# Transposed scores in three PSUM banks, the four maxima of a step through one

## What was changed

The transposed scores take banks 2, 3 and 5 in turn over the whole run of places, so that each waits for the exponential three places back. All four groups of maxima of a step go through bank 6, at places 9, 11, 13 and 15, and each waits until ScalarE has copied the one before; the copies of the first three stand one place after their group, at places 10, 12 and 14, and that of the fourth stays at place 0 of the next step. The first group waits as well until the piece that used bank 6 in this step has been read. The sums of the last step, which use bank 5, wait for the last exponential instead of the last copy.

```diff
+        T_BANKS = (2, 3, 5)
+        MAXIMA_AT = (9, 11, 13, 15)
...
-                past(pe, ex_done, STEP * k + n - 1)
-                o = bank[2 + n % 2][:, :]
+                past(pe, ex_done, STEP * k + n + 1 - len(T_BANKS))
+                o = bank[T_BANKS[(STEP * k + n) % len(T_BANKS)]][:, :]
...
                 pe.wait_ge(mrow_done, k + 1)
-                if j < 2:
-                    past(pe, q2_done, HG * (k - 1) + j + 3)
-                    if k:
-                        wait_for_reader(pe, k - 1, 1)
-                else:
-                    pe.wait_ge(q2_done, HG * k + j - 1)
+                past(pe, q2_done, HG * k + j)
+                if j == 0 and k:
+                    wait_for_reader(pe, k - 1, 1)
                 for t in range(TT):
-                    last = nc.tensor.matmul(bank[5 + j % 2][R_MAX:R_KPOS, t * P:(t + 1) * P], mrows[:, k % 2, t, j, :],
+                    last = nc.tensor.matmul(bank[6][R_MAX:R_KPOS, t * P:(t + 1) * P], mrows[:, k % 2, t, j, :],
...
                 pe.wait_ge(os_done, k + 1)
-                pe.wait_ge(q2_done, HG * STEPS)
+                pe.wait_ge(ex_done, STEP * STEPS)
...
-                    if n in (11, 12, 14, 15) and k + 1 < STEPS:
-                        maxima(k + 1, (11, 12, 14, 15).index(n))
+                    if n in MAXIMA_AT and k + 1 < STEPS:
+                        maxima(k + 1, MAXIMA_AT.index(n))
...
-                nc.scalar.activation(qk[R_MAX:R_KPOS, 0, k % G, j, :], bank[5 + j % 2][R_MAX:R_KPOS, :], ACT.Copy).then_inc(q2_done, 1)
+                nc.scalar.activation(qk[R_MAX:R_KPOS, 0, k % G, j, :], bank[6][R_MAX:R_KPOS, :], ACT.Copy).then_inc(q2_done, 1)
...
-                nc.scalar.activation(pe_[:, j, (TT * k + t) % 3, :], bank[2 + n % 2][:, :], ACT.Exp,
+                nc.scalar.activation(pe_[:, j, (TT * k + t) % 3, :], bank[T_BANKS[(STEP * k + n) % len(T_BANKS)]][:, :], ACT.Exp,
...
-                    if n in (12, 13) and k + 1 < STEPS:
-                        keep_maxima(k + 1, n - 12)
-                    if n == 15 and k + 1 < STEPS:
-                        keep_maxima(k + 1, 2)
+                    if n - 1 in MAXIMA_AT and k + 1 < STEPS:
+                        keep_maxima(k + 1, MAXIMA_AT.index(n - 1))
```

## What the kernel has to compute

```python
Q = (query @ W_q.T).reshape(b, q_len, NUM_HEADS, HEAD_DIM).transpose(0, 2, 1, 3)
...
scores = jnp.einsum('bhqd,bhkd->bhqk', Q, K) * scale
dist = (query_pos[:, :, None] - key_pos[:, None, :]).astype(scores.dtype)
bias = -_slopes(NUM_HEADS)[None, :, None, None] * dist[:, None, :, :]
scores = scores + bias
scores = jnp.where(mask[:, None, :, :] == 0, -jnp.inf, scores)
m = jnp.max(scores, axis=-1, keepdims=True)
e = jnp.exp(scores - m)
attn = e / (1.0 + jnp.sum(e, axis=-1, keepdims=True))
out = jnp.einsum('bhqk,bhkd->bhqd', attn, V)
```

## Where the time went without the edit

| | before |
|---|---|
| time, median of 3 runs (lowest to highest) | 1397.92 us (1396.99 to 1399.13) |
| time of the profiled execution | 1398.97 us |
| its span in the profile | 1397.2 us |
| TensorE (PE) busy | 1118.1 us, 80% |
| VectorE (DVE) busy | 893.7 us, 64% |
| ScalarE (ACT) busy | 682.7 us, 49% |
| GpSimd (POOL) busy | 595.5 us, 43% |
| transposed scores, L845 and L847 | 99.1 us, 256 matmuls, and 85.7 us, 224 recorded |
| plain scores, L833 | 99.6 us, 256 matmuls |
| exponentials, L1187 | 150.8 us, 256 |
| row maxima, L1601 | 173.0 us, 256 |

### Its profile

The page is one execution under the profiler, slowest core; times in us unless marked ns, Lnnn a source line. Parts: engine busy times, 40 slices in busy tenths (PEclk is TensorE's granted clock), DMA queues, the critical chain, the costliest instruction groups (busy, mean ns, idle before and its releaser), DMA issues.

```text
span 1397.2 us, 17492 instructions
## 1 busy us (share of the span) xinstructions
PE 1118.1 (80%) x5042; PEld 617.6 (44%) x5075; DVE 893.7 (64%) x1414; ACT 682.7 (49%) x1190; POOL 595.5 (43%) x334
## 2 busy tenths in 40 slices
PE   6765177778887878887999999999921999999990
PEld 1221033343343333344333434443611999999980
DVE  4888699999998989976766766764230233222325
ACT  2555456546645744633666556666310443444422
POOL 1112598997987988943405023000045112111112
PEclk8887599998999999998999999999965999999995
DMA  5700110300300200027444344120872111111104
GB/s 172 207 1 1 72 69 1 120 6 11 120 0 15 90 30 15 0 85 232 132 119 152 91 139 147 50 60 16 292 273 90 35 38 34 34 37 38 38 23 184
DMA packets 68964, 114.15 MB, mean 82 GB/s; under 512 B 12170, under 2 KB 48970, under 8 KB 66602
## 3 DMA queue, kind: packets, MB, share of 16 engines
q1 hardware_dynamic: 57530, 98.01, 21.6%
q0 software_dynamic: 3408, 9.33, 1.9%
q10 hardware_dynamic: 7976, 6.21, 1.4%
HBM read 83.99 MB, written 31.71 MB: 83 GB/s over the span
## 4 chain that ended last, share of the span: by engine, by line
PE 49%; POOL 14%; issue 12%; DVE 7%; DMA 3%; ACT 3%; ACTq 1%; POOLq 0%; another core or an unknown queue 0%; DVEq 0%; SPq 0%
PE bank L1019 10%; POOL arena L1352 10%; PE bank L1030 10%; PE bank L845 4%; PE bank L749 4%; PE bank L858 4%; PE bank L833 4%; PE bank L847 3%; POOL sorted_x L1427 2%; DVE arena L1524 2%; PE bank L816 2%; PE bank L800 2%; DVE arena L1566 2%; POOL arena L1345 1%; PE bank L872 1%
## 5 line engine op out<-in xcount | busy, mean ns | idle before, releaser
L1352 POOL TENSOR_TENSOR arena<-arena 128x1024 f32<-128x1024 f32 x128 | 297.2, 2354 | 2.5 <-POOL arena L1345 2.2
L1524 DVE TENSOR_TENSOR_SCAN arena<-bank,arena 128x1024 f32<-128x1024 f32 x128 | 290.6, 2280 | 9.0 <-ACT bank L1139 8.6
L749 PE MATMUL bank<-arena,cst 128*128 128x512 f32 x512 | 250.6, 624 | 2.3 <-DVE arena L1548 1.9
L1139 ACT ACTIVATE bank<-arena 128x511 f32 (+1 forms) x256 | 166.0, 681 | 145.3 <-DVE arena L1524 144.9
L1601 DVE CUSTOM_DVE_ANT_0 arena<-bank,arena 128x512 bf16<-128x512 f32 x256 | 173.0, 689 | 94.3 <-PE bank L833 93.3
L1187 ACT ACTIVATE arena<-bank 128x512 f32<-128x512 f32 x256 | 150.8, 598 | 116.4 <-PE bank L847 85.9
L1282 ACT ACTIVATE arena<-bank,arena 128x128 f32<-128x128 f32 x312 | 89.2, 370 | 178.7 <-PE bank L1019 178.7
L725 PE MATMUL bank<-arena,onehot 96*128 (+1 forms) x256 | 82.7, 406 | 109.8 <-DVE arena L1566 96.6
L1433 POOL DMA_INDIRECT results<-arena,place_of x39 | 53.7, 1377 | 237.7 <-DVE arena L1801 237.7
L749 PEld LDWEIGHTS bank<-arena,cst 128*128 128x128 f32 x512 | 101.4, 200 | 104.7 <-issue 85.5
L1019 PE MATMUL bank<-arena 128*128 128x128 f32 x1248 | 147.0, 276 | 0.1
(11 more groups left out here) (183 smaller groups left out, 1457.2 us busy)
## 6 DMA issues: line engine op xcount, KB each, us to landing
arena<-b_rows SPq DMA_DIRECT2D x16, 1024.0 KB, 4.8
arena<-in_we SPq DMA_DIRECT2D x16, 1024.0 KB, 13.0
arena<-oper SPq DMA_DIRECT2D x31, 448.0 KB, 5.2
oper<-arena SPq DMA_DIRECT2D x84, 128.0 KB, 1.9
arena<-sorted_x SPq DMA_DIRECT2D x39, 128.5 KB
arena<-in_mask SPq DMA_DIRECT2D x4, 1024.0 KB, 6.4
arena<-in_maskT SPq DMA_DIRECT2D x4, 1024.0 KB, 5.6
arena<-results SPq DMA_DIRECT2D x8, 512.0 KB, 6.6
```

The source lines that it names most:

```text
L749: last = nc.tensor.matmul(ybank, ident, hs[:, u % RH, j, :], start=q == 0 and j == 0, stop=q == NQ - 1 and j == QN - 1)
L1139: last = nc.scalar.activation(dA[:, u % RA, j, 1:], delta[:, c, tok(b, L - 1, 1)], ACT.Exp, scale=A_neg[:, c, n:n + 1])
L1352: nc.gpsimd.tensor_tensor(hs[:, u % RH], dx[:, c % 2:c % 2 + 1, :].broadcast_to([P, QN, L]), Ball[:, q * QN:(q + 1) * QN, :], ALU.mult).th ...
L1524: nc.vector.tensor_tensor_scan(h, banks[:, u % RA * QN * L:(u % RA + 1) * QN * L], h, 0.0, ALU.mult, ALU.add).then_inc(scan_done, 1)
```

## A guess before measuring

The prediction took TensorE to set the pace of the cross-attention stage. From 1397.9 us it took 7 for the third bank and added 12 for the one bank of the maxima, making 1403; it predicted 1402 us, between 1393 and 1409.

## On the chip

New time over old: 1.0057, so slower.

| | before | after |
|---|---|---|
| time, median of 5 runs (lowest to highest) | 1397.92 us (1395.06 to 1399.31) | 1405.14 us (1404.48 to 1406.49) |
| ratio, 95% interval | | 1.0057 (1.0043 to 1.0071) |
| span of the profiled execution | 1397.2 us | 1403.3 us |
| first to last transposed score, from the trace | 659.0 to 982.7 us, 323.7 us | 660.0 to 988.7 us, 328.7 us |

The kernel is slower by 7.2 us of the medians. In the profiles the span grew by 6.1 us, 5.0 of them between the first and the last transposed score; the other 1.0 us was there when the first one began. The granted clock of TensorE between these two is 0.99 in both profiles. In the kernel after, L847 and L849 are the transposed scores, L835 the plain ones, L871 the maxima, L860 the values, L1186 the exponentials, L1180 the copies of the maxima, L1598 the row maxima and L1591 VectorE's reading of a piece.

The account below looks back on a forecast made before the run.

Parts of the forecast that it names:

- What bounds the stage: Cross-attention, 659 to 983 us: TensorE sets the pace, busy 29.83 of 30 us in 860:890, against ACT's 17.45 us.
- The wait at place 15: Maxima at place 15 wait for ACT's copy behind place 14's exponential: 0.48 us in 15 steps, 7.2 us.
- The waits at places 11, 9 and 13: Place 11 waits in five steps, 2.5 us; VectorE's reads of bank 6 at 9 and ACT's copies at 13, 2 us.
- the two waits for the store of the inverses: Score waits of 1.46 and 1.92 us while ACT stands for that store; nothing given back, place 13's maxima need a later copy.
- The sum of the loss: Waits added by putting all maxima through one bank, at places 15, 11, 9 and 13: about 12 us.
- The gain of the third bank: Transposed scores wait for the exponential three slots back, not two: 4.0 us of seven waits plus 3 estimated, about 7 us.
- an estimate for hidden ones: Parts of transposed scores' waits that hide under the tail of a matmul, put at 3 us of gain.
- The total: Whole kernel: 1397.9 - 7 + 12 = 1403, predicted 1402 us; chance of slower 0.50.
- The strongest case the other way: Hidden waits larger, ACT's lag around the sums absorbed, place 15 waits in VectorE's slack: 1390 us; chance of faster 0.22.

## Looking back

### Why the prediction was right on the time and wrong on the size of both terms

**The main cause.** The change made the kernel slower (1397.92 to 1405.14 us, ratio 1.0057) because all four groups of maxima of a step share one PSUM bank, two places apart, and TensorE, which sets the pace of the stage, stands at a group until ScalarE has copied the one before. The trace shows 14.4 us of such idle time in 21 waits, where the kernel before had none. With one bank for the maxima and no third bank for the scores the kernel took 1406.42 us, so that half alone makes the loss. With the same places, but the maxima in two banks in turn, it took 1396.70 us, which can't be told from before; the two differ in the banks of the maxima alone, and by 9.7 us. With the third bank kept and only the maxima of place 13 sent to another bank, which frees places 13 and 15 of those waits, it took 1395.71 us.

**What bounds the stage: right.** The prediction took TensorE as the engine that sets the pace and looked only at where its queue stands still. ScalarE had the same work after as before (682.4 and 682.7 us) and stood idle longer ahead of its exponentials (121.8 us against 116.4).

**The wait at place 15: right in kind and size.** The step was that the loop through a score, its exponential and the copy behind it is longer than TensorE's other work between two groups, by 0.48 us in each of 15 steps, 7.2 us. The trace has 0.52 us in most steps and 7.2 us in all, in 13 steps. In the other two TensorE had just waited at place 13, and ScalarE had the time. That the totals agree to the tenth is luck: fewer waits, each somewhat longer.

**The waits at places 11, 9 and 13: right in kind.** Place 11 was put at 2.5 us in five steps and shows 3.3 in six; places 9 and 13 were put at 2 us together. Place 9 shows 1.6 us for VectorE's reads of bank 6. At place 13 the two waits for the store of the inverses did not shrink, as forecast: they were 1.46 and 1.92 us at a score before and are 1.85 and 2.02 us at the maxima after, 0.5 us more. Where the maxima of place 13 had another bank, the three banks brought them down: the transposed scores then waited 0.9 us in all for exponentials.

**The sum of the loss: too large.** The prediction put it at 12 us, and the idle time at the maxima, less what stood at the scores in the same two steps, is close to that: 12.6 us. But one bank and the new places, without the third bank, cost 0.59% (0.42 to 0.75), about 8.2 us. The step that failed is to add up the waits alone and to put the move of the groups to other places at nothing. In the trace a group of maxima behind a plain score costs TensorE 0.41 us, and behind the values of a place 0.22 us. The kernel before had all its groups behind scores (one of them, and the same stretch without a group, then values without a group; L833 is the plain scores, L845 the transposed ones, L858 the values, L872 the maxima):

```profile
890.44 0.38 PE L833 MATMUL bank<-arena 111*128 111x512 bf16 x1
890.75 0.39 PE L872 MATMUL bank<-identb,arena 128*3 128x128 bf16 x4
891.07 0.39 PE L845 MATMUL bank<-arena 111*128 111x512 bf16 x1
...
892.59 0.38 PE L833 MATMUL bank<-arena 111*128 111x512 bf16 x1
892.81 0.38 PE L845 MATMUL bank<-arena 111*128 111x512 bf16 x1
...
893.55 1.07 PE L858 MATMUL bank<-arena 128*32 128x512 f32 x8
894.55 0.39 PE L845 MATMUL bank<-arena 111*128 111x512 bf16 x1
```

The kernel after has those of places 9 and 13, 30 of 60, behind values (L860 the values, L871 the maxima, L847 the transposed scores):

```profile
893.50 1.06 PE L860 MATMUL bank<-arena 128*32 128x512 f32 x8
894.40 0.39 PE L871 MATMUL bank<-identb,arena 128*3 128x128 bf16 x4
894.72 0.39 PE L847 MATMUL bank<-arena 111*128 111x512 bf16 x1
```

From start to start the group takes 0.63 - 0.22 = 0.41 us there and 1.22 - 1.00 = 0.22 us here. By an estimate from these rows the 30 groups give back between 5 and 6 us, more than the 3.8 by which the loss fell short of the forecast. No run shows this gain by itself as time: with the places alone moved the kernel came out 0.07% under the kernel before, with an interval from -0.23 to +0.08%, and in its profile one wait of TensorE for VectorE, 4.31 us long, stood against it.

**The gain of the third bank: too large by most of it.** It was put at 7 us, 4.0 of visible waits and 3 of an estimate for hidden ones, for which it gave no row. Under the one bank for the maxima the third bank gave 1.3 us (1406.42 to 1405.14), which the runs don't tell from nothing. Two things that stood in its way can be read in the two traces. The transposed scores' waits for exponentials were 3.7 us with two banks and none with three, but the value matmuls, which need the same exponentials whatever bank the scores use, went from 0.7 to 2.5 us: where ScalarE is late after the copy of the sums, a wait of 1.03 us at a score became one of 0.46 at the values. That leaves 1.9 us. And with three banks TensorE's granted clock fell to 0.50 for 6.8 us of the stage, after the two long waits at place 13, while with two it was 1.00 throughout: 3.4 us by the estimate from the spacing of the matmuls. Whether the clock falls so in every execution of the one kernel and not of the other is open, so the 1.3 us are not the worth of the bank alone. With the maxima of place 13 in another bank, the third bank was worth 4.5 us (1400.19 to 1395.71). There it also took up the two late exponentials behind the store of the inverses, which in the changed kernel the maxima waited for in any case.

**The total.** The forecast of 1402 us, slower, rests on -7 and +12, a net of 5; the runs have about -1.3 and +8.2, a net of 7. The two terms were too large by 5.7 and 3.8 us, and the errors went against each other. That the total was nearer than its parts is luck.

**The strongest case the other way fell.** It held that the waits at place 15 lie in slack that VectorE leaves. Between the first and the last transposed score TensorE never waited for VectorE's row maxima, before or after (all 3.2 us of such waits lie ahead of that), and freeing places 13 and 15 gave 9.4 us.

**Banks and rotation.** The Trainium skill, in "Perfetto Trace Analysis", section Matmuls, advises that independent matmul groups rotate through different PSUM banks, so that the reading of one overlaps the next group's matmuls. The trace agrees, from the other side: the maxima lost their rotation and show 14.4 us of waits for the reader. The Trainium skill, in "PSUM — Partial Sum Buffer", section Specifications (TRN2), has 8 banks in a partition. This kernel uses banks 0 to 7; beside those of the transposed scores and the maxima they hold plain scores, values and pieces, and the run that sent one group to bank 7 paid three waits of 0.44 us for the piece that had to be read from it first.

### What to carry to other kernels

A PSUM bank taken from one rotation for another is a trade of two loops: for each, count what the slow engine in order has to do between the matmul and the release of its bank (here an exponential that stands ahead of the copy, 0.60 + 0.59 us), against what TensorE has to do before it needs the bank again. A group that is small for TensorE (0.22 to 0.41 us, by what stands ahead of it) can cost more by its release (0.52 us of idle time) than by its work. When groups move, price their new neighbours as well as their waits. Before a deeper rotation is credited with a wait, look for the next instruction that needs the same result: the wait may only move there.

### What was not expected

The kernel with the places alone changed had the widest spread, 1393.28 to 1403.38 us. In its profile VectorE once waited 5.71 us for the inverses to land in SBUF, and held a plain score of TensorE for 4.31 us behind it (start, us, operation):

```profile
704.17 0.69 DVE L1629 TENSOR_TENSOR arena<-arena 128x512 f32<-128x512 f32 x1 [5.71 <-DMA arena<-inv_rows]
...
705.53 0.61 PE L835 MATMUL bank<-arena 111*128 111x512 bf16 x1 [4.31 <-DVE arena L1598]
```

Up to the last transposed score, VectorE's idle time ahead of that line was 16.4 us in this kernel, and 15.8 us in the one with three banks for the scores and place 13 in bank 7; it was 9.3 us in the kernel before and 7.7 us in the kernel after. That a step which runs faster on TensorE meets the transfer instead is a reading of these numbers that was not tested. The two longest executions also had the lowest mean granted clocks, 0.910 and 0.911, and the shortest 0.919. Whether the transfer or the clock is what spreads the runs was not tried.
